# A routed transformer block on one core: dispatched rows in fp32, turned on TensorE instead of by the transposing DMA

**Profile.** How to read it: one execution, slowest core, us unless ns; L and a number is a source line. 1 busy time by engine, 2 the same in 40 slices (tenths; PEclk the granted TensorE clock), 3 DMA queues, 4 the chain that set the end, 5 groups by cost and what they waited for, 6 DMA issues and landing times.

```text
span 652.6 us, 14709 instructions
## 1 busy us (share of the span) xinstructions
PE 542.7 (83%) x4299; PEld 443.5 (68%) x4300; DVE 430.1 (66%) x809; ACT 280.9 (43%) x582; POOL 395.8 (61%) x415
## 2 busy tenths in 40 slices
PE   0668889788979898841399999999999999999882
PEld 0246677667767776731288888888888888887661
DVE  3789899999999999457055555555555555555431
ACT  3426556365656473530143333334444433334340
POOL 1322345758576675666218777776777777787542
PEclk9878989879898898775599999999999999999997
DMA  8200614171625152424514544444444444443422
GB/s 241 87 2 0 194 61 159 41 222 60 213 77 188 56 180 74 163 97 138 141 19 65 61 57 64 65 65 63 65 60 64 61 61 64 65 60 47 61 29 23
DMA packets 80653, 57.32 MB, mean 88 GB/s; under 512 B 50914, under 2 KB 75106, under 8 KB 80610
## 3 DMA queue, kind: packets, MB, share of 16 engines
q1 hardware_dynamic: 67316, 38.97, 22.8%
q0 software_dynamic: 13296, 17.83, 16.6%
HBM read 22.79 MB, written 24.68 MB: 73 GB/s over the span
## 4 chain that ended last, share of the span: by engine, by line
PE 55%; DVE 28%; issue 6%; DMA 4%; ACT 3%; SPq 2%; POOL 1%; DVEq 0%; POOLq 0%; ACTq 0%
PE ps L550 29%; PE ps L564 14%; DVE ff L757 6%; PE ps L386 3%; DVE wes L835 3%; DVE st L712 2%; PE ps L560 2%; DVE onehot L808 2%; DVE ff L725 2%; DVE xr L844 2%; DVE qt L752 1%; DMA out<-x2T,xT 1%; DVE qq L746 1%; PE ps L379 1%; DMA qt<-wqkv 1%
## 5 line engine op out<-in xcount | busy, mean ns | idle before, releaser
L550 PE MATMUL ps<-rows,wes 128*128 128x256 f16 (+1 forms) x1872 | 203.3, 266 | 21.0 <-DMA rows<-dispatched_rows 19.7
L550 PEld LDWEIGHTS ps<-rows,wes 128*128 x1872 | 174.3, 98 | 45.6 <-issue 22.8
L1082 POOL DMA_INDIRECT out<-x2T,xT x71 | 114.9, 1618 | 91.5 <-DVE x2T L985 72.3
L1020 POOL DMA_INDIRECT dispatched_rows<-rows,dest x64 | 71.7, 1120 | 26.9 <-issue 24.4
L694 ACT ACTIVATE kk<-ps,b1s 128x256 f32<-128x256 f32 (+1 forms) x80 | 36.2, 453 | 95.5 <-PE ps L550 95.4
L694 ACT ACTIVATE qq<-ps,b1s 128x256 f32<-128x256 f32 (+1 forms) x76 | 34.8, 457 | 92.4 <-PE ps L550 92.3
L972 DVE TENSOR_SCALAR ff<-ff 128x1024 f32<-128x1024 f32 (+1 forms) x20 | 14.2, 710 | 89.1 <-ACT ff L696 89.1
L1071 POOL TENSOR_TENSOR wrow<-xT,pt 128x2 f32<-128x2 f32 (+1 forms) x39 | 56.4, 1447 | 9.7 <-DMA xT<-dispatched_rows 9.7
L972 DVE TENSOR_SCALAR at<-at 128x1024 f32<-128x1024 f32 (+1 forms) x19 | 13.2, 693 | 68.0 <-ACT at L696 68.0
L386 PE MATMUL ps<-xT,wp 128*128 128x512 f16 x192 | 48.2, 405 | 9.5 <-ACT kk L632 5.1
L564 PE MATMUL ps<-wes,ots 128*128 x432 | 53.4, 273 | 0.0
(11 more groups left out here) (146 smaller groups left out, 1013.7 us busy)
## 6 DMA issues: line engine op xcount, KB each, us to landing
wst<-we SPq DMA_DIRECT2D x24, 512.0 KB, 3.8
xs<-x SPq DMA_DIRECT2D x8, 512.0 KB, 4.7
xr<-x SPq DMA_DIRECT2D x8, 512.0 KB, 4.2
out<-xr SPq DMA_DIRECT2D x8, 512.0 KB, 2.9
dispatched_rows<-pads SPq DMA_DIRECT2D x9, 260.0 KB, 3.5
out<-x2T,xT POOLq DMA_INDIRECT x71, 3.9
dispatched_rows<-rows,dest POOLq DMA_INDIRECT x64, 3.5
qt<-wqkv SPq DMA_DIRECT2D x1, 768.0 KB, 7.7
```

The source lines that it names most:

```text
L550: mm = pe.matmul(bank(j)[:, g * RT:g * RT + i.rows], lhs, xTm(i)[:, 2 * c + k, :], start=n == 0, stop=n == len(terms) - 1)
L1020: pool.indirect_dma_start(rows_dram, bass.IndirectOffsetOnAxis(ap=dest[:, z.par, i, c_:c_ + 1], axis=0), rows_i[:, z.par, c_, :], None).th ...
L1082: pool.indirect_dma_start(out, bass.IndirectOffsetOnAxis(ap=meta(z, I32)[:, s, 0:1], axis=0), y_of(z)[:, s], None, compute_op=ALU.add).the ...
```

**Old kernel.**

| what | value |
|---|---|
| median of three runs | 654.1 us |
| profiled execution: its own time | 654.47 us |
| its span in the trace | 652.6 us |
| PE busy | 542.7 us (83%) |
| VectorE (DVE) busy | 430.1 us (66%) |
| GpSimd (POOL) busy | 395.8 us (61%) |
| ScalarE (ACT) busy | 280.9 us (43%) |

**Task.**

```python
# x: (8, 512, 256) fp32
q, f, v = silu(xn @ Wq.T), sigmoid(xn @ Wk.T), xn @ Wv.T        # xn = layernorm(x), 2 heads of 128
S = exp(log_sigmoid(f))[..., None] * S + (1 - f) v^T            # gated linear attention, over 512 steps
x = x + rmsnorm(q S, norm_w) @ Wo.T
xf = layernorm(x).reshape(4096, 256)
weights, sel = top_k(xf @ gate_w, k=2); weights = softmax(weights)   # 8 experts, 2 for each token
h = swiglu(xf @ dense_1_w[e].T + b1[e])                         # 256 -> 2*512 -> 512
y = h @ dense_2_w[e].T + b2[e]                                  # 512 -> 256
x = x + sum over the two chosen experts of weight * y
```

**Modification.** A dispatched row now holds its 256 values in fp32, followed by the same four words; normalise2 writes the values straight into the row buffer. The tiles come in by a plain DMA. For each tile, one ahead, TensorE transposes the fp32 rows into a PSUM bank (four 128x128 transposes for 256 rows), ScalarE copies the bank to the high half and VectorE subtracts to get the low half. In the first stage, ScalarE no longer copies a high half of the rows and GpSimd no longer subtracts a low half; ScalarE writes three routing words into the row (two sigmoids and the expert), which VectorE did before. The scale of the weights moves to the end, and their difference is taken by GpSimd in one more small step per tile. Of the three weight chunks of a sequence, the low half of the middle one (q = 1) is made by GpSimd from a chunk that ScalarE has scaled in place; the next low half on VectorE waits for it.

```diff
-        rows = sb("rows", [P, 2, C, ROW], F16)
+        rows = sb("rows", [P, 2, C, WORDS])
...
             def tile_in(j, c):
-                sp.dma_start_transpose(xTm(i), rows16_dram[bass.ds(row, i.rows), 0:2 * D]).then_inc(xg_in[i.slot], 16)
-                sp.dma_start(meta(i, I32), rows_dram[bass.ds(row, i.rows), D:D + 4].rearrange("(s p) n -> p s n", p=P)).then_inc(xm_in[i.slot], 16)
+                sp.dma_start(row_buffer(rows_i, i), rows_dram[bass.ds(row, i.rows), :].rearrange("(s p) n -> p s n", p=P)).then_inc(xg_in[i.slot], 16)
...
+            def tile_transposed(i):                       # TensorE
+                wait(pe, xg_in[i.slot], i.turn * 16 + 16)
+                wait(pe, "xl_ready", i.upto(1, -1))
+                for k in range(KD):
+                    for s in range(i.parts):
+                        mm = pe.transpose(bank(4 + i.par)[:, k * i.rows + s * P:k * i.rows + (s + 1) * P],
+                                          row_buffer(rows, i)[:, s, k * P:(k + 1) * P], ident)
+                mm.then_inc(S["tx_done"], 1)
             def up(i, e):
-                pe.wait_ge(xg_in[i.slot], i.turn * 16 + 16)
+                pe.wait_ge(S["xl_ready"], i.upto(1))
...
-            def tile(j, c, u=True, d=True):
+            def tile(j, c, t=True, u=True, d=True):
                 i = Tile(j, c)
+                if t:
+                    tile_transposed(Tile(j, c + 1))
...
             def high_weights(b, q, slot):                 # ScalarE
+                if q == 1:
+                    wait(act, "we_high", m + 1)
+                    act.activation(wst[:, slot], wst[:, slot], ACT.Copy, scale=SW).then_inc(S["we_scaled"], 1)
             def normalise2(b):
-                    act.activation(xn2[:, c], xr[:, c], ACT.Identity, bias=sh2[:, c:c + 1], scale=rs2[:, c:c + 1])\
+                    act.activation(rows[:, b.par, c, 0:D], xr[:, c], ACT.Identity, bias=sh2[:, c:c + 1], scale=rs2[:, c:c + 1])\
...
-                    act.activation(rows[:, z.par, :, 0:D], xn2[:], ACT.Copy).then_inc(S["rowhi_ready"], 1)
...
-                        act.activation(wsig[:, i], gap[:], ACT.Sigmoid, scale=sign / SX).then_inc(S["wsig_ready"], 1)
+                        act.activation(words[:, :, D + 1 + i], gap[:], ACT.Sigmoid, scale=sign / SX).then_inc(S["wsig_ready"], 1)
+                    act.activation(words[:, :, D + 3], lidx[:, :, 0], ACT.Copy).then_inc(S["wsig_ready"], 1)
...
+                    act.activation(xTm(a)[:, 0:KD, :], bank(4 + a.par)[:, 0:KD * a.rows].rearrange("p (q t) -> p q t", t=a.rows), ACT.Copy)\
+                        .then_inc(S["xh_ready"], 1)
...
             def route_b(z):                               # VectorE
-                dve.wait_ge(S["wsig_ready"], z.upto(2))
-                words = rows32[:, z.par]
-                step(dve.tensor_copy(words[:, :, D + 3], lidx[:, :, 0]), hold=False)
-                step(dve.tensor_scalar(words[:, :, D + 1], wsig[:, 1], 1 / (SH * SW), None, ALU.mult))
-                step(dve.scalar_tensor_tensor(out=words[:, :, D + 2], in0=wsig[:, 0], scalar=1 / (SH * SW), in1=words[:, :, D + 1],
-                                              op0=ALU.mult, op1=ALU.subtract), hold=False)
             def low_weights(b, q):
+                wait(dve, "we_low", m)
...
-                if m:
-                    low_weights(b, 1)
                 if n:
                     low_half(a1)
...
+                    dve.tensor_tensor(xTm(a)[:, KD:2 * KD, :], bank(4 + a.par)[:, 0:KD * a.rows].rearrange("p (q t) -> p q t", t=a.rows),
+                                      xTm(a)[:, 0:KD, :], ALU.subtract).then_inc(S["xl_ready"], 1)
...
+                def low_weights(q):                       # GpSimd
+                    m, slot = b.n * CPS + q, (CPS * c + q) % 2
+                    pool.wait_ge(S["we_scaled"], b.upto(1))
+                    pool.wait_ge(S["we_low"], m)
+                    pool.tensor_tensor(wes[:, 1, bass.ds(m * WCH, WCH)], wst[:, slot], wes[:, 0, bass.ds(m * WCH, WCH)],
+                                       ALU.subtract).then_inc(S["we_low"], 1)
...
-                    pool.tensor_tensor(rows[:, z.par, :, D:2 * D], xn2[:], rows[:, z.par, :, 0:D], ALU.subtract).then_inc(S["rowlo_ready"], 1)
...
                     rstd(b, mv2, "ln2_var", rs2, sh2, "rstd2", "ln2_mv", "xn2_ready")
+                    low_weights(1)
                 if r:
                     dispatch(0)
...
-                    pool.tensor_tensor(w, same, m[:, :, 2], ALU.mult).then_inc(S["w_ready"], 1)
+                    pool.tensor_tensor(w, m[:, :, 2], m[:, :, 1], ALU.subtract).then_inc(S["w_ready"], 1)
+                    pool.wait_ge(S["w_ready"], i.upto(WSTEPS, 3))
+                    pool.tensor_tensor(w, same, w, ALU.mult).then_inc(S["w_ready"], 1)
```

More of the change, by code:

```diff
@@ L45 @@
 CPS = NCH // NSEQ
-SETUP, ROUTE_A, ROUTE_B, PLAN, WSTEPS = 16, 12, 8, 29, 4
+SETUP, ROUTE_A, ROUTE_B, PLAN, WSTEPS = 16, 12, 5, 29, 5
 CF = {}
@@ L94, in build_kernel @@
     rows_dram = nc.dram_tensor("dispatched_rows", (SPARE + REGION, WORDS), I32).ap()
-    rows16_dram = rows_dram.bitcast(F16)
     with ExitStack() as ctx:
@@ L131, in build_kernel @@
         ots = sb("ots", [P, NH, L])
-        xn2 = sb("xn2", [P, C, D])
         x2T = sb("x2T", [P, KD, L])
-        rows = sb("rows", [P, 2, C, ROW], F16)
+        rows = sb("rows", [P, 2, C, WORDS])
         st = sb("st", [P, C, 6])
@@ L155, in build_kernel @@
         msel = sb("msel", [P, C, E], F16)
-        wsig = sb("wsig", [P, 2, C])
         cnt = sb("cnt", [P, E])
@@ L191, in build_kernel @@
         names = """x_in0 x_in1 xr_in x2_out small_in wq_in wo_in const_in st_in0 st_in1 pads_in pad_out zero_out
-            setup split_high split_low we_high we_low
+            setup split_high split_low we_high we_scaled we_low
             ln1_stats ln1_mv ln1_var rstd1 xn_ready t1_done xT_ready kp_done qp_done vp_done
@@ L195, in build_kernel @@
             a_done at_ready kt_done kts_ready kv_done sm_ready ot_done ots_ready sq_ready ss_done ssv_ready rms_ready
-            y_done x2_ready ln2_stats ln2_mv ln2_var rstd2 xn2_ready rowhi_ready rowlo_ready x2t_done x2T_ready lg_done
+            y_done x2_ready ln2_stats ln2_mv ln2_var rstd2 xn2_ready x2t_done x2T_ready lg_done
             route_a wsig_ready rk_done route_b tok_ready disp0 disp1 plan_done
-            xg_in0 xg_in1 xg_in2 xg_in3 xm_in0 xm_in1 xm_in2 xm_in3 g1_done sv_ready h_ready g2_done y_ready w_ready added held""".split()
+            xg_in0 xg_in1 xg_in2 xg_in3 tx_done xh_ready xl_ready g1_done sv_ready h_ready g2_done y_ready w_ready added held""".split()
         S = {n: sem(n) for n in names}
         x_in, disp, st_in = ([S[f"{n}{i}"] for i in range(2)] for n in ("x_in", "disp", "st_in"))
-        xg_in, xm_in = ([S[f"{n}{i}"] for i in range(4)] for n in ("xg_in", "xm_in"))
-        rows32 = rows[:].bitcast(F32)
+        xg_in = [S[f"xg_in{i}"] for i in range(4)]
         rows_i = rows[:].bitcast(I32)
@@ L218, in xTm, with row_buffer @@
         def xTm(i):
-            return flat(rows)[:, i.slot * 4 * RT:i.slot * 4 * RT + 4 * i.rows].rearrange("p (q t) -> p q t", t=i.rows)
-        def meta(i, dt):
-            return flat(xT).bitcast(dt)[:, i.slot * SR * 4:i.slot * SR * 4 + i.parts * 4].rearrange("p (s w) -> p s w", w=4)
+            return flat(xT)[:, i.par * 4 * RT:i.par * 4 * RT + 4 * i.rows].rearrange("p (q t) -> p q t", t=i.rows)
+        def row_buffer(t, i):
+            return t[:, i.slot // 2, i.slot % 2 * SR:i.slot % 2 * SR + i.parts]
         def silu_of(i):
@@ L232, in hhl @@
         def hhl(i):
-            return flat((ots, xn2)[i.par]).bitcast(F16)[:, 0:2 * FJ * i.rows].rearrange("p (a q t) -> p a q t", a=2, t=i.rows)
+            return flat((ots, dd)[i.par]).bitcast(F16)[:, 0:2 * FJ * i.rows].rearrange("p (a q t) -> p a q t", a=2, t=i.rows)
         def y_of(i):
@@ L349, in tile_in @@
                 i = Tile(j, c)
-                wait_apart(sp, ("g1_done", i.upto(FJ, -3 * FJ)),
+                wait_apart(sp, ("tx_done", i.upto(1, -3)),
                                ("added", i.upto_parts(16, 4)))
                 row = sp.value_load(roff[0:1, bass.ds(i.n, 1)], min_val=0, max_val=SPARE)
-                sp.dma_start_transpose(xTm(i), rows16_dram[bass.ds(row, i.rows), 0:2 * D]).then_inc(xg_in[i.slot], 16)
-                sp.dma_start(meta(i, I32), rows_dram[bass.ds(row, i.rows), D:D + 4].rearrange("(s p) n -> p s n", p=P)).then_inc(xm_in[i.slot], 16)
+                sp.dma_start(row_buffer(rows_i, i), rows_dram[bass.ds(row, i.rows), :].rearrange("(s p) n -> p s n", p=P)).then_inc(xg_in[i.slot], 16)
             for c in range(7):
@@ L475, in transposed_x2 @@
                     for c in range(C):
-                        mm = pe.transpose(bank(k)[:, chunk(c)], xn2[:, c, k * P:(k + 1) * P], ident)
+                        mm = pe.transpose(bank(k)[:, chunk(c)], rows[:, b.par, c, k * P:(k + 1) * P], ident)
```

(68 more changed lines are left out.)

**Estimate beforehand.** The prediction took VectorE to bound the first stage and TensorE the second. It summed 654 + 19 (second stage) - 4 (first stage) = 669 us, with a range of 661 to 676 and a chance of 0.94 for slower.

**Outcome.** New time over old: 1.1457, so slower.

The changed kernel takes 748.3 us (747.7 to 751.57) against 653.99 us before: a ratio of 1.1457, with a 95% interval from 1.1399 to 1.1514. The prediction was 669 us, in a range of 661 to 676. The profiled execution took 747.84 us, its span is 746.0 us.

The account below looks back on a forecast made before the run.

Parts of the forecast that it names:

- run a tile ahead and hide: Second stage: ScalarE's copy and VectorE's subtraction of the transposed rows cost nothing, except for the first tile.
- the transposing DMA was not what TensorE waited for: Second stage: TensorE did not wait for the old transposing load, so dropping it gives nothing back.
- The price of the transposes: Second stage: 142 fp32 transposes added to saturated TensorE, at 0.115 to 0.13 us each, cost 16 to 18 us.
- The first tile's transposes, copy, subtraction and handovers: Start of the second stage: only the first tile pays for these steps, about 2 us.
- Forecast for the second stage: +19 us: Second stage: transposes on saturated TensorE plus the first tile's start add about 19 us.
- forecast -4 us: First stage, VectorE the limit: about 4 us saved over eight sequences.
- The part that was priced: First stage: waiting for GpSimd's low half leaves VectorE 0.3 to 0.5 of 1.6 us in most iterations.
- the price said 2 to 4 us: First stage: VectorE's forecast gain of 0.3 to 0.5 us for each sequence, taken as the cost of undoing the move.
- The way to the other side: Both stages: full 1.6 us return eight times (-13 us), transposes cost 8 us, start 2 us: about 651 us; faster 0.03.

**Why the prediction was wrong.**

**The main cause: a tile's rows are asked for one tile sooner than their buffer is free.** The changed kernel transposes tile c+1 ahead of the first matmul of tile c, so it wants rows one tile earlier than the old kernel, which needed them at the first matmul itself. But with a tile's rows come the token numbers that steer the add of its result to the output, so the load of a tile waits until the add of the tile four back has landed; that wait was in the kernel before and stayed. With four buffers the loop from a load to the add that lets a later load go then spans two tiles of TensorE's work in place of three. The loop needs 24.3 us, two tiles of work only 17.9 us (2 x 8.93). With six buffers in place of four the changed kernel took 652.85 us in place of 748.3, and its second stage, from the start of its first matmul, 345.5 us in place of 445.4: about 100 us were this wait. The other way round, the old kernel with its load held for the add of the tile three back took 768.48 us.

The step that failed is the statement that the copy on ScalarE and the subtraction on VectorE, which split the transposed rows into halves, "run a tile ahead and hide". To run a tile ahead, the rows must have landed a tile ahead, and the prediction priced the work of the new steps without asking when their input could arrive. The trace of the kernel before had the answer, in four lines of its timeline:

```profile
402.12 1.64 POOL L1082 DMA_INDIRECT out<-x2T,xT  x1 [0.30 <-issue]
...
405.03 5.40 PE L550 MATMUL ps<-rows,wes 128*128 128x256 f16 x48
...
406.86 1.25 SPq L353 DMA_TRANSPOSE rows<-dispatched_rows  x1
...
413.52 5.40 PE L550 MATMUL ps<-rows,wes 128*128 128x256 f16 x48
```

The add issued at 402.12 us lands 3.9 us later (the page's median), the load goes out at 406.86, lands 3.2 us after that (again the median), near 410.1 us, and is used at 413.52. The slack is 3.4 us, hidden behind a TensorE that shows as 100% busy. A kernel that wants the rows one tile, 8.5 us, sooner must wait. With the transposes moved behind the first matmul, so that they ask 5.3 us later, the changed kernel with four buffers took 658.81 us.

That the transposing DMA was not what TensorE waited for was true, with TensorE busy for 40.00 of 40 us; but the plain load in its place became what TensorE waits for, 87.3 us in all ahead of the transposes.

**The price of the transposes was about right.** Forecast 0.115 to 0.13 us each; with the wait gone, four took 0.44 us, 0.11 us each, and a tile went from 8.50 to 8.93 us. The first tile's transposes, copy, subtraction and handovers, forecast at 2 us, took 2.7 us (302.62 to 305.30 in the kernel with six buffers). Forecast for the second stage: +19 us; without the wait it grew by 13.3 us from its first matmul, or 16 us with the 2.7 us ahead of it.

**The first stage was mis-sized: forecast -4 us, measured -19.8 us** up to the first matmul of the second stage. In the kernel with six buffers it is -15.1 us, in the one with the transposes moved -21.8 us; their first stage has the same code, so single executions of it lie up to 6.7 us apart. (The first tile's 2.7 us, which the prediction counted to the second stage, are in these figures, so without them the stage became shorter by that much more.) The part that was priced is the low half of a weight chunk that moves to GpSimd, for which VectorE then has to wait. That wait was there: in seven of the eight sequences of the changed kernel's trace VectorE's next low half waits 0.33 to 3.73 us for it. But the move was worth more than its price: with the low half put back on VectorE the kernel with six buffers took 659.3 us in place of 652.85, between 4.7 and 10.6 us more depending on what it is compared with, where the price said 2 to 4 us.

What the prediction left out is that the subtraction on GpSimd which the change removes had been holding up VectorE. Timeline of the kernel before:

```profile
123.67 6.14 DVE L835 SCALAR_TENSOR_TENSOR wes<-wst,wes 128x1024 f32 x1
124.04 2.12 POOL L1034 TENSOR_TENSOR rows<-xn,rows 128x1024 f16<-128x1024 f32 x1
...
126.25 2.47 POOL L1026 TENSOR_TENSOR kk<-kk,ff 128x512 f32<-128x512 f32 x2
```

A 1.2 us pass of VectorE took 6.14 us; it ended 1.09 us after GpSimd's row of passes had ended at 128.72. In most of the other sequences it was the one-hot steps (which mark each token's chosen experts) that met GpSimd's passes: 824 ns on average before, 188 ns after, 10 us in sum over 16 of them (12.5 to 2.4 us). With a subtraction of the same size put back on GpSimd in the same place, and its result used by nobody, the kernel with six buffers took 662.69 us in place of 652.85, the one-hot steps rose to 552 ns, and one low half to 4.57 us. That shows the cause of some 10 us of the difference; how the rest divides between the move of the low half and the small steps that are gone from VectorE is not shown. The Trainium skill, in "SBUF — State Buffer", section "Who interferes with whom", says that a VectorE instruction with two SBUF inputs and a GpSimd instruction that reads SBUF exclude each other, the second waiting until the first is done. The trace agrees: each of the slow VectorE steps reads two operands from SBUF, and 6.14 us against 1.2 us is the price.

So 654 - 20 + 113 is the measured sum, split at the first matmul of the second stage, where 654 - 4 + 19 was forecast. Two errors of opposite sign were made, and the larger one, 100 us, is the wait for row buffers. The way to the other side that the prediction named (651 us, if GpSimd never held VectorE and the transposes cost half) is near what six buffers gave, 652.85 us, but by coincidence: GpSimd did hold VectorE, the transposes cost nearly their full price, and the first stage paid for them, some 10 us of it by the subtraction that GpSimd no longer makes.

**What to carry to other kernels.**

When a step is moved ahead in a pipeline, price the arrival of its input as well as its work: find what releases the buffer it is loaded into, and measure in the old trace how much earlier than its use the load lands. A saturated engine hides that slack, and it can be much smaller than the number of buffers suggests: four buffers here gave 3.4 us, since the release comes at the far end, when the result has been added in DRAM. And work taken off an engine with idle time can still pay where its passes hold up the busy one: from 180 to 240 us of the kernel before GpSimd was busy for 43.68 us and VectorE for 57.05, and one GpSimd pass for each sequence was worth 10 us.

**What the runs showed of the hardware.**

First, a waiting VectorE instruction seems not to have got in between GpSimd's passes in a row. The low half that started at 123.67 us in the kernel before met four of them (the subtraction, the copy of token numbers and two key products); its record ends 1.09 us after the last, about the 1.2 us that it takes alone. With the subtraction put back in the kernel with six buffers, one ended 1.08 us after the last again.

Second, the wait cost more than its own length, by the clock. With TensorE idle for 4.0 to 4.5 us before the transposes of every second tile, the granted clock of the changed kernel was 0.54 to 0.57 from 448.1 to 452.0 us, about the lower of its two levels (1.2 GHz), and 1.00, the upper one (2.4 GHz), from there to the next gap. The 48 matmuls behind the gap took 6.56 us; with six buffers, where TensorE had no gap and the clock was 1.00 throughout the stretch from 440 to 480 us, 48 matmuls took 5.24 us. Over the whole run, the mean of one such matmul of 256 rows was 290 ns with four buffers and 274 ns with six, which is 18 us less busy time (192.2 to 174.0).
